# Two equal parts of a feed-forward network in each half of a scan step

**Profile.** One profiled execution on the slowest core, in us unless ns is written; L12 is line 12 of the kernel. 1 busy time (PEld: TensorE's weight loads), 2 busy tenths in 40 slices (PEclk: granted clock), 3 DMA queues, 4 the chain that ended last, 5 costly groups with the idle time before them and its releaser, 6 DMA issues.

```text
span 4767.1 us, 60207 instructions
## 1 busy us (share of the span) xinstructions
PE 3723.7 (78%) x14592; PEld 2106.0 (44%) x14592; DVE 4329.8 (91%) x4525; ACT 2941.4 (62%) x6242; POOL 3801.6 (80%) x2316
## 2 busy tenths in 40 slices
PE   2446978878797887978788697887879788797878
PEld 0113534445353544535445353544535354453555
DVE  2999999999999999999999999999999999999951
ACT  4566666666666667666666766666666666766521
POOL 4888888798887888888888888878888888888731
PEclk6677989989898998989999898998989899898989
DMA  4544545554444544445454454555445455444522
GB/s 131 165 130 134 157 137 157 155 159 131 143 148 137 166 148 138 142 146 152 142 169 141 127 158 138 147 158 162 130 128 156 135 158 152 148 137 143 156 77 75
DMA packets 332317, 680.80 MB, mean 143 GB/s; under 512 B 86848, under 2 KB 88128, under 8 KB 331904
## 3 DMA queue, kind: packets, MB, share of 16 engines
q1 hardware_dynamic: 331904, 676.19, 48.0%
HBM read 583.58 MB, written 92.27 MB: 142 GB/s over the span
## 4 chain that ended last, share of the span: by engine, by line
PE 34%; DVE 26%; POOL 17%; issue 12%; SPq 5%; ACT 4%; DMA 2%; DVEq 1%; POOLq 0%; ACTq 0%
PE misc L463 31%; DVE dA L927 13%; POOL states L812 10%; DVE states L937 7%; POOL tmp L824 3%; PE y L463 3%; SPq L395 2%; DMA gate_up_w<-gu_scratch 1%; SPq L376 1%; ACT dA L619 1%; POOL xc L831 1%; DVE misc L973 1%; DVE misc L966 1%; DVE hid L959 1%; ACT tmp L642 1%
## 5 line engine op out<-in xcount | busy, mean ns | idle before, releaser
L812 POOL TENSOR_TENSOR states<-dd_rep,b_rep 128x1024 f32<-128x1024 f32 x1024 | 2404.8, 2361 | 488.0 <-PE y L463 486.4
L927 DVE TENSOR_TENSOR_SCAN dA<-dA,carry,states 128x512 f32<-128x512 f32 x2048 | 2592.3, 1277 | 90.9 <-ACT dA L619 81.3
L619 ACT ACTIVATE dA<-dd_rep,a_neg 128x512 f32<-128x512 f32 x2048 | 1331.4, 684 | 974.2 <-DVE states L937 918.4
L463 PE MATMUL misc<-xnT,gate_up_w 128*128 128x256 f32 x6144 | 1487.7, 400 | 208.7 <-DVE dd L976 132.8
L463 PEld LDWEIGHTS misc<-xnT,gate_up_w 128*128 128x128 f32 x6144 | 1208.3, 200 | 589.1 <-issue 246.5
L937 DVE TENSOR_TENSOR states<-dA,c_rep 128x1024 f32<-128x1024 f32 x1024 | 1233.2, 1204 | 0.0
L463 PE MATMUL y<-states,fold 128*32 128x512 f32 x4096 | 569.3, 679 | 548.6 <-DVE states L937 548.6
L463 PE MATMUL misc<-down_w,hid 128*128 128x512 f32 x1536 | 681.2, 595 | 20.7 <-DVE hid L959 20.7
L463 PE MATMUL misc<-x_in,in_w 128*128 128x512 f32 x1024 | 530.7, 646 | 98.6 <-ACT xnT L714 56.8
L463 PEld LDWEIGHTS y<-states,fold 128*32 128x32 f32 x4096 | 115.8, 118 | 884.9 <-issue 615.1
L463 PEld LDWEIGHTS misc<-down_w,hid 128*128 128x128 f32 x1536 | 288.0, 190 | 390.7 <-issue 385.1
(11 more groups left out here) (63 smaller groups left out, 2954.9 us busy)
## 6 DMA issues: line engine op xcount, KB each, us to landing
dd_rep<-dd_scratch SPq DMA_DIRECT2D x4096, 64.0 KB, 2.1
gate_up_w<-gu_scratch SPq DMA_DIRECT2D x384, 512.0 KB, 4.1
dd_scratch<-dd SPq DMA_DIRECT2D x128, 512.0 KB, 5.2
b_rep<-bc_scratch SPq DMA_DIRECT2D x256, 128.0 KB, 2.8
c_rep<-bc_scratch SPq DMA_DIRECT2D x256, 128.0 KB, 3.2
x_in<-xT_dram SPq DMA_DIRECT2D x32, 512.0 KB, 5.2
res<-x_dram SPq DMA_DIRECT2D x16, 1024.0 KB, 5.4
out_dram<-xn SPq DMA_DIRECT2D x16, 1024.0 KB, 4.4
```

The lines of the kernel that those rows point to most:

```text
L463: return nc.tensor.matmul(out_, lhsT, rhs, start=(k == 0), stop=(k == n - 1), skip_group_check=True)
L619: nc.scalar.activation(dA[:, k % 2, j, :], dd_rep[:, r, 0, :], ACT.Exp, scale=a_neg[:, hh, BLK * b + r, 2 * p + j:2 * p + j + 1]).then_inc ...
L812: nc.gpsimd.tensor_tensor(states[:, k % SLOTS, :, :], dd_rep[:, r, 1, :].unsqueeze(1).broadcast_to([P, 2, T]), b_rep[:, 2 * p:2 * p + 2, : ...
L927: last = nc.vector.tensor_tensor_scan(dA[:, k % 2, j, :], dA[:, k % 2, j, :], states[:, k % SLOTS, j, :], carry[:, hh, BLK * b + r, n1:n1 ...
```

**Timings so far.**

| | before |
|---|---|
| time, median of 3 | 4766.6 us (4765.19 to 4777.65) |
| profiled execution, its own time | 4769.01 us |
| its span | 4767.1 us |
| VectorE (DVE) busy | 4329.8 us, 91% |
| GpSimd (POOL) busy | 3801.6 us, 80% |
| TensorE (PE) busy | 3723.7 us, 78% |
| ScalarE (ACT) busy | 2941.4 us, 62% |
| chain that ended last, by engine | PE 34%, DVE 26%, POOL 17%, issue 12% |

**Reference program.**

```python
def _mamba(x, in_w, conv_w, conv_b, xproj_w, dt_w, dt_b, A_log, Dp, out_w):
    xh, z = jnp.split(jnp.einsum('bld,ed->ble', x, in_w), 2, axis=-1)
    xc = _silu(causal_conv4(xh, conv_w) + conv_b)
    dt, Bm, Cm = jnp.split(jnp.einsum('bld,ed->ble', xc, xproj_w), [32, 48], axis=-1)
    delta = jax.nn.softplus(jnp.einsum('blr,dr->bld', dt, dt_w) + dt_b)
    dA = jnp.exp(delta[..., None] * -jnp.exp(A_log))
    # h = h * dA_t + delta_t * B_t * xc_t ;  y_t = sum over 16 states of h * C_t
    return jnp.einsum('bld,od->blo', (y + xc * Dp) * _silu(z), out_w)

x = layernorm(x + concat(mamba(x[..., :256]), mamba(flip(x[..., 256:]))))   # norm 1
hidden = _silu(x @ w_gate.T / 127) * (x @ w_up.T / 127)
x = layernorm(x + hidden @ w_down.T / 127)                                   # norm 2
```

**Modification.** The two parts of the feed-forward network get the same ticks in both halves of a step. Each half holds one turn (tick 13), twelve gate-up products (from tick 14 to the other half's tick 0, or to tick 29) and two down-projections (ticks 2 to 4, and 8, 10 and 12). The second pair of down-projections, and the norm of its 256 rows, is done in the first half of the next step, and the loop gets one more step at its end. Norm 2 is done for 256 rows at a time, at ticks 14, 15 and 17 of either half, and is stored in two halves. Norm 1 is applied to 256 rows at tick 11 and to the others at tick 25. The semaphores of the two norms are separate.

```diff
-NORM1_STATS, NORM1_RSTD, NORM1_APPLY = 8, 9, 11
-NORM2_STATS, NORM2_RSTD, NORM2_APPLY = 1, 2, 4
-TURN_TICK = (13, 9)
-G_TICK = [(0, k) for k in (15, 16, 17, 19, 21, 24, 26, 27, 28, 29, 30, 31)] + \
-         [(1, k) for k in (11, 12, 13, 14, 15, 16, 17, 19, 21, 24, 26, 27)]
-W_TICK = [[(1, 0), (1, 1), (1, 2)], [(1, 3), (1, 4), (1, 5)], [(1, 28), (1, 29), (1, 29)], [(1, 30), (1, 31), (1, 31)]]
-DOWN_TICK = [(1, 3), (1, 6), (1, 30)]
+NORM1_STATS, NORM1_RSTD, NORM1_APPLY = 8, 9, (11, 25)
+NORM2_STATS, NORM2_RSTD, NORM2_APPLY = 14, 15, 17
+TURN_TICK = 13
+G_TICK = [(0, k) for k in (14, 16, 17, 19, 20, 22, 23, 24, 27, 28, 31)] + [(1, 0)] + \
+         [(1, k) for k in (14, 15, 16, 17, 19, 20, 22, 23, 24, 27, 28, 29)]
+W_TICK = [[(h, k) for k in ks] for h in (1, 0) for ks in ((2, 3, 4), (8, 10, 12))]
+DOWN_TICK = [(1, 5), (1, 13), (0, 5), (0, 13)]
...
     if c < 0:
         return {"front"} if h == 1 else set()
-    if c >= chunks:
-        return {0: {"fin", "ffn"}, 1: {"ffn"}}[h]
+    if c > chunks:
+        return {"tail"} if h == 0 else set()
+    if c == chunks:
+        return {0: {"fin", "ffn", "tail"}, 1: {"ffn"}}[h]
     parts = {"scan"}
+    if c > 1 and h == 0:
+        parts.add("tail")
...
+        def norm2_of(c, hh):
+            return (2 * (c - 1), (0, 1)) if hh else (2 * (c - 2) + 1, (2, 3))
...
-                    if hh == 0 and k == 8 and not early(c, 2):
-                        sp.wait_ge(s_norm, (2 * (c - 2) + 2) * TB)
-                        sp.dma_start(out[bass.ds((c - 2) * T, T), :].rearrange("(b p) f -> p b f", p=P),
-                                     xn[:, :, :]).then_inc(s_stored, 16)
+                    if "ffn" in parts and hh == 1 and k == NORM2_APPLY + 3 or "tail" in parts and k == NORM2_APPLY + 3:
+                        n, bs = norm2_of(c, hh)
+                        sp.wait_ge(s_norm[1], 2 * n + 2)
+                        sp.dma_start(out[bass.ds(n * 2 * P, 2 * P), :].rearrange("(b p) f -> p b f", p=P),
+                                     xn[:, bs[0]:bs[0] + 2, :]).then_inc(s_stored, 16)
...
-                        if TURN_TICK[hh] == k:
+                        if TURN_TICK == k:
                             turn_norm(0)
                             turn_norm(1)
...
-            def rstd_steps(which, cc):
-                w, k = which, 2 * cc + which
+            def rstd_steps(w, n, bs):
...
-            def norm_stats(which, cc):
-                k = 2 * cc + which
+            def norm_stats(which, n, bs):
...
-                    if hh == 0 and not early(c, 2) and k == NORM2_STATS:
-                        j = down_out(c - 1, 1, 3)
-                        freed(dve, j)
-                        norm_stats(1, c - 2)
+                    for tb in range(4):
+                        if DOWN_TICK[tb] == (hh, k) and ("ffn" if tb < 2 else "tail") in parts:
+                            last_down = down_out(c, hh, tb)
+                    if "tail" in parts and k == NORM2_STATS or "ffn" in parts and hh == 1 and k == NORM2_STATS:
+                        freed(dve, last_down)
+                        norm_stats(1, *norm2_of(c, hh))
```

More of the change, by code:

```diff
@@ L84, in pe_order @@
                 out.append((k, f"D{b}", "front", None))
-        if TURN_TICK[hh] == k:
-            out += [(k, f"T{2 * hh}", "ffn", None), (k, f"T{2 * hh + 1}", "ffn", None)]
         for tb in range(4):
@@ L89, in pe_order @@
                 if W_TICK[tb][third] == (hh, k):
-                    out.append((k, f"W{tb}", "ffn", third))
+                    out.append((k, f"W{tb}", "ffn" if tb < 2 else "tail", third))
+        if TURN_TICK == k:
+            out += [(k, f"T{2 * hh}", "ffn", None), (k, f"T{2 * hh + 1}", "ffn", None)]
         for f, at in enumerate(G_TICK):
@@ L277, in mamba_pair_ffn_kernel @@
         s_gated = sem("y_gated")
[L278 to L281, removed]
+        s_stats = [sem(f"norm{w}_stats") for w in (1, 2)]
+        s_mv = [sem(f"norm{w}_mean_var") for w in (1, 2)]
+        s_rstd = [sem(f"norm{w}_rstd_steps") for w in (1, 2)]
+        s_norm = [sem(f"norm{w}_applied") for w in (1, 2)]
         s_gth = sem("gate_tanh_ready")
@@ L304, in over_chunks @@
             step(CH)
+            step(CH + 1)
         def early(c, n):
@@ L412, in half @@
                         load_rows(un, qn, *((0, 0), (1, 0), (0, 1))[k - 28], early(c, 0))
-                    if hh == 0 and k == 8 and not early(c, 2):
-                        sp.wait_ge(s_norm, (2 * (c - 2) + 2) * TB)
-                        sp.dma_start(out[bass.ds((c - 2) * T, T), :].rearrange("(b p) f -> p b f", p=P),
-                                     xn[:, :, :]).then_inc(s_stored, 16)
-                    if hh == 0 and k == 15 and "scan" in parts and not early(c, 1):
-                        sp.wait_ge(s_norm, (2 * (c - 1) + 1) * TB)
+                    if "ffn" in parts and hh == 1 and k == NORM2_APPLY + 3 or "tail" in parts and k == NORM2_APPLY + 3:
[3 more added lines that the diff above has]
+                                     xn[:, bs[0]:bs[0] + 2, :]).then_inc(s_stored, 16)
+                    if hh == 0 and k == NORM1_APPLY[1] + 2 and "scan" in parts and not early(c, 1):
+                        sp.wait_ge(s_norm[0], c * TB)
                         sp.dma_start(res[:, :, :], x[bass.ds(c * T, T), :].rearrange("(b p) f -> p b f", p=P)
@@ L452, in _ @@
             over_chunks(sp, step)
-            sp.wait_ge(s_norm, 2 * CH * TB)
-            sp.dma_start(out[(CH - 1) * T:, :].rearrange("(b p) f -> p b f", p=P), xn[:, :, :]).then_inc(s_stored, 16)
-            sp.wait_ge(s_stored, 16 * CH)
+            sp.wait_ge(s_stored, 16 * 2 * CH)
         @block.tensor
@@ L519, in turn_norm @@
                     j = job(f"T{2 * hh + j2}")
-                    pe.wait_ge(s_norm, (2 * (c - 1) + 1) * TB)
+                    pe.wait_ge(s_norm[0], (c - 1) * TB + 2 * (hh + 1))
                     for i in range(2):
@@ L547, in down @@
                         if tb % 2 == 0:
-                            pe.wait_ge(s_hid, 24 * (c - 1) + FT * (tb // 2) + f + 1)
+                            pe.wait_ge(s_hid, 24 * (c - 1 - tb // 2) + FT * (tb // 2) + f + 1)
                         last = mm(misc[:, j.bank, :], hid[:, f, (tb % 2) * P:(tb % 2 + 1) * P],
@@ L573, in half @@
                             dt_proj(b)
+                    for tb in range(4):
+                        for third in range(3):
+                            if W_TICK[tb][third] == (hh, k) and ("ffn" if tb < 2 else "tail") in parts:
+                                down(tb, third)
                     if "ffn" in parts:
-                        if TURN_TICK[hh] == k:
+                        if TURN_TICK == k:
                             turn_norm(0)
                             turn_norm(1)
[L578 to L581, removed]
                         for f24 in range(24):
@@ L698, in z_tanh, with norm_apply @@
                     nc.scalar.activation(zs[:, b % 2, :], misc[:, j.bank, :], ACT.Tanh).then_inc(s_zth, 1)
[L700 to L705, removed]
+                def norm_apply(which, n, bs):
+                    act.wait_ge(s_rstd[which], 4 * (n + 1))
+                    if which == 0 and not early(n, 1):
+                        act.wait_ge(s_stored, 16 * (2 * n - 1 + bs[0] // 2))
                     for b in bs:
@@ L708, in norm_apply @@
                                              bias=shift[:, which, b:b + 1], scale=rstd[:, which, b:b + 1]
-                                             ).then_inc(s_norm, 1)
+                                             ).then_inc(s_norm[which], 1)
                 def turned_norm_out(j2):
@@ L752, in half @@
                                 z_tanh(b)
-                    if hh == 0 and not early(c, 2) and k in (NORM2_APPLY, NORM2_APPLY + 1):
-                        norm_apply(1, c - 2, (0, 1) if k == NORM2_APPLY else (2, 3))
+                    if "tail" in parts and k == NORM2_APPLY or "ffn" in parts and hh == 1 and k == NORM2_APPLY:
+                        norm_apply(1, *norm2_of(c, hh))
                     if "ffn" in parts:
-                        if hh == 0 and k in (NORM1_APPLY, NORM1_APPLY + 1):
-                            norm_apply(0, c - 1, (0, 1) if k == NORM1_APPLY else (2, 3))
-                        if TURN_TICK[hh] + 1 == k:
+                        if hh == 0 and k in NORM1_APPLY:
+                            norm_apply(0, c - 1, (0, 1) if k == NORM1_APPLY[0] else (2, 3))
+                        if TURN_TICK + 1 == k:
                             turned_norm_out(0)
@@ L769, in _ @@
             over_chunks(act, step)
[L770 to L773, removed]
         @block.gpsimd
@@ L785, in _ @@
             pool.wait_ge(s_zero, 6 + NF)
-            def rstd_steps(which, cc):
-                w, k = which, 2 * cc + which
[L789 to L797, removed]
+            def rstd_steps(w, n, bs):
+                back = (1, 2)[w]
+                pool.wait_ge(s_mv[w], n + 1)
```

(37 more changed lines are left out.)

**Predicted.** VectorE was taken to bound the kernel; recovered waits less new ones gave net some 6 us a step, 90 us over 15 steps, hence 4677 us, range 4615 to 4765.

**After the run.** The kernel needs nearly the same time, 0.4% more.

| | before | after |
|---|---|---|
| time, median of 13 runs each | 4766.6 us (4761.64 to 4777.65) | 4786.0 us (4774.64 to 4798.5) |
| ratio to before, 95% interval | | 1.004 [1.003, 1.005] |
| profiled execution, its own time | 4769.01 us | 4786.0 us |
| span | 4767.1 us | 4784.2 us |

The kernel became 0.4% slower, where 1.9% faster was forecast. These lines are from the page of the kernel after: busy time with its share of the span, then the chain that ended last.

A forecast was written before the change was run, and what follows sets the result against it.

The forecast's parts named there:

- VectorE bounds the kernel, and a schedule can win only its idle time: Steady stretch: VectorE is busy 270.3 of the 282 us a step of 512 rows takes; only its waits can be won.
- The jam: Down-projections, 10.46 us each, directly ahead of the 7.07 us output projection on full TensorE; most of VectorE's 4.9 us a step goes.
- a third of VectorE's other waits: VectorE's waits for ScalarE's exponentials and gate, 7.3 us a step together; a third of them was estimated to go.
- Ticks 2 to 4 ask TensorE for 12.4 of 13.2 us: One down-projection and a 1.9 us input projection were to fit in these ticks of 4.4 us each, tick 4 tight.
- a loss of perhaps 1 us a step: New waits at the sums of ticks 5 and 13, perhaps 1 us a step, set against the gain.
- The way to the other side: TensorE, waiting in order for turned rows and banks, delays VectorE in both halves: 2 us a step more, 4797 us; slower 0.12.
- Four more small GpSimd instructions a step: Added GpSimd work, counted against the gain with no separate time given.
- A few us lost and a few back at the end: Second down-projections of the chunk before last enter the drained step, a few us; the half-size last norm gives a few back.

**Why the prediction was wrong.**

The main cause: after the move TensorE had to wait at the head of each half for x, whose load came too late, and a gate-up product stood in a tick in which its PSUM bank is not yet free. With both waits taken away, and the down-projections left where the change put them, the kernel took 4626.6 us. That is 159 us under the change as given (4786.0 us) and 140 us under the kernel before (4766.6 us): the two waits cost more than the rest of the change won.

- **VectorE bounds the kernel, and a schedule can win only its idle time: right.** Its busy time stayed (4329.8 us before, 4326.4 after), and its idle time was 12.2 us a step before, 14.2 after and 4.3 in the kernel with both waits out. Of the 9.1 us a step that this kernel won over before (282.2 to 273.1 us), 7.9 are idle time.
- **The jam goes, and with a third of VectorE's other waits that is some 6 us a step, 90 us: right in kind.** The jam is the two down-projections packed ahead of the output projection at the start of the second half (the forecast called them those of the first half). The change as given shortened the second half from 144.3 to 141.0 us, but VectorE's other waits rose, from 1900 to 3500 us from 31.5 to 38.5 us for the exponentials and from 9.4 to 25.3 us for the gate. With both new waits out, the exponentials' were 13.0 us and the gate's 10.4.
- **Ticks 2 to 4 ask TensorE for 12.4 of 13.2 us, with a loss of perhaps 1 us a step: the step that failed.** The 13.2 us are three mean ticks. Where VectorE does not idle, ticks 2 to 4 take 11.1 us (in all 13 first halves counted of the kernel before), so 12.4 us run past them unless TensorE starts ahead of tick 2. And the sum took for granted that TensorE can begin, at full clock. It could not: it came to the projection of x ahead of x, and waited 39.4 us for it in 1600 us, which it had not done before. In the second halves this is because a down-projection no longer keeps TensorE busy until x lands; in the first halves more because x's load is itself issued 4.3 us later than before, measured from VectorE's tick 0. In one first half looked at closely, a wait of 2.39 us was followed by matmuls at a granted clock of 0.50, together 5.4 us, and the down-projection and the sum of tick 5 stand behind them in TensorE's list. VectorE idled 4.9 us a step in ticks 3 to 8 of the first half, which went from 137.9 to 142.9 us. With the load of x issued earlier and nothing else changed the kernel took 4690.0 us, 96 us under the change; the same edit in the kernel before gave 4773.5 us, ratio 1.0005 [0.9995, 1.0015].
- **What the sum left out: one entry of the new table for the gate-up products.** At tick 23 a product takes the bank that VectorE frees late in the same tick, and VectorE wants the product a tick later. With the products of ticks 23 and 24 one tick later, VectorE's wait for the gate was 6.9 us in 1600 us instead of 25.3, and the kernel took 4724.1 us, 62 us under the change.
- **The way to the other side, that banks which a down-projection holds from tick 8 to 13 cost 2 us a step, 4797 us: near in number, by luck.** VectorE did idle 2.0 us a step more (4786.0 us), but not there: with both new waits out and those down-projections at the same ticks it idled 4.3 us a step in all.
- **Four more small GpSimd instructions a step: no cost seen.** GpSimd was busy 11.5 us longer over the whole run (3801.6 to 3813.1 us), and no wait of its for the norm's mean and variance is in its list from 1900 to 3500 us, where before there were 4.2 us.
- **A few us lost and a few back at the end: it came out as a gain of 10 us.** From the start of the last scan half to the end of the program it is 305.3 us instead of 315.3.

The range was missed because each term was costed as work, and none as a place in a list. TensorE's longer busy time (3814.4 us, 3723.7 before, for the same matmuls) I read in the same way, as matmuls at the lower clock after waits: most of it lies in the sums of y (631.5 us, 569.3 before) and the input projections (575.1 us, 530.7 before).

That what a transfer waits for is waited out in its issuing queue, ahead of all that stands behind it there, fits what the Trainium skill says ("DMA: Bandwidth & Descriptors", section "Anatomy of one DMA — SWDGE (gpsimd) path"): "any semaphore wait happens on the issuing sequencer before dispatch". That section is on GpSimd's transfers; SyncE's queue agrees here, with 104.9 us of waits for the exponentials before it issued spreads, from 1900 to 3500 us of the kernel after. Ahead of the load of x in the half looked at, however, the trace has next to no such wait: 18 transfers, issued one after another, took 11.1 us.

**What to carry to other kernels.**

Before work is moved off an in-order engine, ask which transfer had been landing behind it, and whether the move makes that transfer's issue later: a load that never shows up as a wait may be late all the same, and the wait appears when the cover goes. Costing a new slot takes more than its busy time: find how long those very ticks are, when the operand lands, when the buffer comes free and who reads the result how soon, for the slot and for everything ahead of it in the list. When a balanced schedule gains nothing, compare idle time tick by tick; two separate new waits can hide a good change, and here each could be undone alone.

**What the runs showed of the hardware.**

Idle time on TensorE was paid for twice. After 9.57 us of idle time the sum of y took 3.64 us instead of 1.92, x's projection after another 2.39 us took 3.78 instead of 1.98, and a gate-up product after 3.54 us took 6.69 instead of 3.72; the granted clock was 0.50 to 0.57 in these stretches, and 1.00 where TensorE had been kept busy (30.57 of 32 us, from 2034 to 2066 us of the kernel before). The Trainium skill ("TensorE: Matmul & The Clock Gate", section "What's actually happening") has just these two states, 1.2 and 2.4 GHz, and the nearly halved speeds agree. Against the run with x's load earlier, where the stretch from the sum of tick 1 to the sum of tick 5 took 15.8 us instead of 21.3, the wait of 2.39 us cost 5.4 us.

Issuing transfers takes time of its own: the 18 ahead of x's load took SyncE 11.1 us, 0.6 us each, with next to no wait between them. With the load two ticks earlier in the same queue it was issued 5.4 us before VectorE's tick 0 in the first halves, instead of 4.9 us after it.
